# Summing an adjacency's rows: three pairs of chunks added on VectorE before TensorE, small work moved to GpSimd and ScalarE

## The edit

For graphs 2 to 7, VectorE adds chunks 0 and 1, 2 and 3, 4 and 5 of the adjacency into `pair_sum`, which lies in the columns of `w2_sb`; `degree_rows` then sums chunks 6 and 7 and the three pair sums, in that order. So w2 is loaded late, after the last row sum. The gate's bias of graphs 1 to 7 is added on GpSimd instead of VectorE. ScalarE copies `deg_rows` and scales `f_hom` of graphs 2 to 7, tile by tile. At the start x of graph 0 comes on SyncE's queue, and the first adjacency is issued behind it.

```diff
+        pair_sum = w2_sb[:, 0:PAIRS * N].rearrange("p (s n) -> p s n", s=PAIRS)      # PAIRS = 3
@@ sync
             sp.dma_start(w_raw[:, 0:GN + NE], weights).then_inc(w_loaded, 16)
+            load_rows(0, 0)
             load_turned(0, 0)
-            sp.wait_ge(w_loaded, 16)
+            sp.wait_ge(x_loaded[0], 16)
             load_adj_half(0)
...
             step(1, 1)
-            sp.dma_start(w2_sb[:, :], w2_t).then_inc(s_wexp, 16)
...
             step(B - 2, 0, nxt2=False, nxt3=False)
+            sp.wait_ge(deg_rows_summed, B - 1)
+            sp.dma_start(w2_sb[:, :], w2_t).then_inc(s_wexp, 16)
@@ gpsimd
+            def gate_bias(b, par):
+                pool.wait_ge(proj_read, T * (b + 1))
+                held()
+                g = proj_sb[:, par, :, 2 * D:GN]
+                pool.tensor_tensor(g, g, b_gate_sb[:, :].rearrange("p (o d) -> p o d", o=1).broadcast_to((P, T, D)),
+                                   ALU.add).then_inc(gate_biased, 1)
...
             with pool.Fori(1, B // 2 - 1) as i:
+                gate_bias(2 * i + 1, 1)
                 scatter(2 * i - 1, 1, i - 1, range(K * T))
+                gate_bias(2 * i + 2, 0)
                 scatter(2 * i, 0, i, range(K * T))
+            gate_bias(B - 1, 1)
@@ tensor, degree_rows
-                for c in range(T):
-                    if c % 2 == 0:
+                paired = 0 if isinstance(b, int) and b < 2 else PAIRS
+                parts = [c for c in range(T) if c >= 2 * paired] + [-1 - n for n in range(paired)]
+                for c in parts:
+                    if c < 0:
+                        pe.wait_ge(pairs_added, PAIRS * (b - 2) - c)
+                    if c >= 0 and c % 2 == 0:
                         pe.wait_ge(adj_loaded[par][c // 2], 16 * (r + 1))
+                    of = adj_sb[:, par, c * N:(c + 1) * N] if c >= 0 else pair_sum[:, -1 - c, :]
                     for j in range(QT):
...
@@ tensor, first_step (after the weights are centred) and step
+                keep_busy(2)
...
-                aggregate(b, par, 0, range(3, 6))
+                late = 2 if isinstance(b, int) and b == 1 else 0
+                aggregate(b, par, 0, range(3, 6 + late))
@@ scalar
+            def degree_rows_evac(b):
+                act.wait_ge(deg_rows_summed, b)
+                act.activation(deg_rows[:, :], deg_rows_ps, ACT.Copy).then_inc(deg_rows_ready, 1)
...
+            def scale_f_hom(b, par, h):
+                act.wait_ge(proj_read, T * b + (h + 1) * HALF)
+                act.wait_ge(roots_ready, b + 2)
+                if h == 1:
+                    act.wait_ge(f_hom_ready, 2 * b + 1)
+                for j in range(HALF):
+                    t = h * HALF + j
+                    m = act.activation(proj_sb[:, par, t, 0:D], proj_sb[:, par, t, 0:D], ACT.Copy,
+                                       scale=roots[:, 1 - par, DEG, t:t + 1])
+                m.then_inc(f_hom_ready, 1)
@@ scalar, step
                 hom_evac(b - 1, 1 - par, r - 1 + par, 1)
-                gate(b, par)
+                scale_f_hom(b, par, 1)
                 evac_next(0)
                 elu_exp(b - 1, 1 - par, 1)
+                gate(b, par)
                 evac_next(1)
-                turned_evac(b - 1)
+                turned_evac(b - 1, halves=range(0, 1))
+                degree_rows_evac(b + 1)
+                turned_evac(b - 1, halves=range(1, 2))
...
                 evac_next(5)
+                scale_f_hom(b + 1, 1 - par, 0)
@@ vector
+            def add_pair(b, par, r, n):
+                dve.wait_ge(adj_loaded[par][n], 16 * (r + 1))
+                dve.sem_inc(dve_waits, 1)
+                dve.tensor_tensor(pair_sum[:, n, :], adj_sb[:, par, 2 * n * N:(2 * n + 1) * N],
+                                  adj_sb[:, par, (2 * n + 1) * N:(2 * n + 2) * N], ALU.add).then_inc(pairs_added, 1)
@@ vector, step
-                gate_bias(b, par)
+                add_pair(b + 1, 1 - par, r + par, 0)
                 combine(b - 1, 1 - par, 1)
+                add_pair(b + 1, 1 - par, r + par, 1)
+                add_pair(b + 1, 1 - par, r + par, 2)
                 residual(b - 1, 1 - par, 1)
...
-                degree_rows(b + 1)
                 inverse_roots(b, par, range(DEG, VAR_X1 + 1))
-                scale_f_hom(b + 1, 1 - par, 0)
                 combine(b, par, 0)
...
-                scale_f_hom(b + 1, 1 - par, 1)
                 row_stats(b, par, range(0, HALF))
```

More of the change, by code:

```diff
@@ L80, in build @@
     QN = N // QT
+    PAIRS = 3
     GP = P // QT
@@ L234, in build @@
         deg_summed = sem("deg_summed")
+        pairs_added = sem("pairs_added")
         adj_0_loaded = [[sem(f"adj_0_loaded{q}") for q in range(QT)], adj_loaded[0]]
@@ L552, in pad_ids @@
                           base=K * TOK, channel_multiplier=1).then_inc(pads_ready, 1)
+            def gate_bias(b, par):
[4 more added lines that the diff above has]
+                                   ALU.add).then_inc(gate_biased, 1)
+            pool.wait_ge(s_const, 32)
+            pool.wait_ge(gate_biased, 1)
+            gate_bias(1, 1)
+            gate_bias(2, 0)
             scatter(0, 0, 0, range(K * T))
@@ L641, in degree_rows @@
                     pe.wait_ge(slots_ready, b - 2)
-                for c in range(T):
-                    if c % 2 == 0:
+                paired = 0 if isinstance(b, int) and b < 2 else PAIRS
[4 more added lines that the diff above has]
+                    if c >= 0 and c % 2 == 0:
                         pe.wait_ge(adj_loaded[par][c // 2], 16 * (r + 1))
+                    of = adj_sb[:, par, c * N:(c + 1) * N] if c >= 0 else pair_sum[:, -1 - c, :]
                     for j in range(QT):
-                        at = c * N + j * QN
-                        m = pe.matmul(deg_rows_ps[j * GP:(j + 1) * GP, :], ones_f[:, 0:GP], adj_sb[:, par, at:at + QN],
-                                      start=(c == 0), stop=(c == T - 1), skip_group_check=True)
+                        m = pe.matmul(deg_rows_ps[j * GP:(j + 1) * GP, :], ones_f[:, 0:GP], of[:, j * QN:(j + 1) * QN],
+                                      start=(c == 2 * paired), stop=(c == (-paired if paired else T - 1)),
+                                      skip_group_check=True)
                 m.then_inc(deg_rows_summed, 1)
@@ L801, in step @@
                 projected_next(2)
-                aggregate(b, par, 0, range(6, 7))
+                if not late:
+                    aggregate(b, par, 0, range(6, 7))
                 degree(b + 1)
@@ L805, in step @@
                 router_rows(b - 1)
-                aggregate(b, par, 0, range(7, T))
+                if not late:
+                    aggregate(b, par, 0, range(7, T))
                 router(b - 1)
@@ L1034, in first_step @@
             def first_step():
-                act.dma_start(x1[:, 0:TD], x[0, :, :]).then_inc(x_loaded[0], 16)
                 act.wait_ge(centring_ready, 1)
@@ L1047, in first_step @@
                 hom_evac(0, 0, 0, 0)
+                degree_rows_evac(1)
                 elu_exp(0, 0, 0)
@@ L1188, in x_stats @@
                 dve.wait_ge(x_stats_ready, b + 1)
-            def degree_rows(b):
-                dve.wait_ge(deg_rows_summed, b)
-                dve.tensor_copy(deg_rows[:, :], deg_rows_ps).then_inc(deg_rows_ready, 1)
             def inverse_roots(b, par, rows, parts=range(5)):
@@ L1513, in first_step @@
                 combine(0, 0, 0)
-                degree_rows(1)
                 inverse_roots(0, 0, range(DEG, VAR_X1))
@@ L1517, in first_step @@
                 residual(0, 0, 0)
-                scale_f_hom(1, 1, 1)
                 row_stats(0, 0, range(0, HALF))
```

## The program it belongs to

```python
x = x + gnn(layernorm(x), adj, W_t, b_t, W_h, theta)        # x 8x1024x128, adj 8x1024x1024
x = x + ffn(layernorm(x), Wg, bg, W1, b1, W2, b2)

def gnn(x, adj, W_t, b_t, W_h, theta):
    norm  = (sum(adj, axis=-1) + 1e-6) ** -0.5              # the degrees: row sums of adj
    f_hom = (x @ theta) * norm
    f_hom = (adj @ f_hom) * norm
    f_het = x @ W_h
    gate  = sigmoid(x @ W_t + b_t)
    return elu(gate * f_hom + (1 - gate) * f_het)
# ffn: scores = x @ Wg.T + bg, top 2 of 8, softmax; relu(x @ W1.T + b1) @ W2.T + b2 of both, weighted
```

## Where the time went without the edit

| what | us |
|---|---|
| median of 3 runs | 493.76 |
| the profiled execution: its own time / its span | 498.92 / 497.1 |
| busy in the span: PE / DVE / ACT / POOL | 474.4 / 343.9 / 266.6 / 265.6 |
| busy in 150 to 180 us: PE / DVE / ACT / POOL | 30.00 / 25.81 / 17.02 / 18.17 |
| the same stretch: share of the DMA engines, granted TensorE clock | 0.80, 1.00 |
| PE's longest waits up to 230 us: weights at the start; adjacency quarter; `deg_rows`; `picked_upto` | 2.1; 1.8; 1.1; 1.0 (2 times) |
| issue of w2 (2,048 KB) / its time to landing | at 72.17 / 12.4 |

### Profiler output for the unedited kernel

The page is one execution under the profiler, slowest core; times in us unless marked ns, Lnnn a source line. Parts: engine busy times, 40 slices in busy tenths (PEclk is TensorE's granted clock), DMA queues, the critical chain, the costliest instruction groups (busy, mean ns, idle before and its releaser), DMA issues.

```text
span 497.1 us, 15160 instructions
## 1 busy us (share of the span) xinstructions
PE 474.4 (95%) x4235; PEld 432.6 (87%) x4236; DVE 343.9 (69%) x1543; ACT 266.6 (54%) x807; POOL 265.6 (53%) x294
## 2 busy tenths in 40 slices
PE   7999999989999999999999999999999999999990
PEld 4788687868787888889999999989999999999990
DVE  3558797969888888987676764544555446777785
ACT  2252464646464737466566565555556555555550
POOL 3000007575675757577777777777554544545451
PEclk9999999999999999999999999999999999999995
DMA  7996389997879681397878888888777889899996
GB/s 258 393 416 267 129 307 351 328 392 246 308 242 332 212 315 49 100 322 187 233 211 242 244 229 212 246 238 232 206 216 197 219 259 311 267 313 306 332 320 227
DMA packets 72527, 129.43 MB, mean 260 GB/s; under 512 B 10544, under 2 KB 38960, under 8 KB 68768
## 3 DMA queue, kind: packets, MB, share of 16 engines
q1 hardware_dynamic: 60256, 105.58, 67.9%
q0 software_dynamic: 8416, 17.38, 9.7%
q10 hardware_dynamic: 3808, 5.90, 3.2%
HBM read 97.87 MB, written 22.56 MB: 242 GB/s over the span
## 4 chain that ended last, share of the span: by engine, by line
PE 78%; DVE 7%; DMA 7%; issue 4%; SPq 2%; POOL 1%; ACT 1%; DVEq 0%; POOLq 0%; ACTq 0%
PE bank L860 22%; PE bank L874 21%; PE bank L681 16%; PE bank L668 8%; PE bank L647 4%; PE bank L850 3%; DMA adj_sb<-in_adj_t 2%; DMA expert_out<-adj_sb 2%; POOL expert_out L566 1%; PE bank L595 1%; DMA adj_sb<-routed 1%; DMA w_raw<-in_weights 1%; PE bank L739 1%; DVE stats L1170 1%; PE bank L603 1%
## 5 line engine op out<-in xcount | busy, mean ns | idle before, releaser
L544 POOL DMA_INDIRECT routed<-payload,slot x128 | 130.9, 1023 | 131.2 <-DVE slot L1377 79.7
L566 POOL DMA_INDIRECT expert_out<-adj_sb x135 | 130.3, 965 | 89.6 <-ACT adj_sb L997 59.8
L860 PE MATMUL bank<-w_sb,adj_sb 128*128 x1080 | 143.6, 276 | 0.3 <-issue 0.2
L874 PE MATMUL bank<-adj_sb 128*128 128x128 f32 x1080 | 142.7, 275 | 0.0
L860 PEld LDWEIGHTS bank<-w_sb,adj_sb 128*128 128x128 f32 x1080 | 131.3, 192 | 1.4 <-issue 0.6
L874 PEld LDWEIGHTS bank<-adj_sb 128*128 128x128 f32 x1080 | 131.4, 192 | 0.0
L681 PEld LDWEIGHTS bank<-proj_sb,adj_sb 128*128 128x128 f32 x960 | 116.0, 192 | 15.2 <-issue 3.1
L681 PE MATMUL bank<-proj_sb,adj_sb 128*128 128x128 f32 x960 | 119.6, 276 | 0.2 <-DVE proj_sb L1241 0.2
L1596 DVE TENSOR_SCALAR adj_sb<-bank,adj_sb 128x128 f32<-128x128 f32 x270 | 82.3, 347 | 51.6 <-PE bank L874 48.4
L997 ACT ACTIVATE adj_sb<-adj_sb 128x128 f32<-128x128 f32 x135 | 54.3, 402 | 109.7 <-DVE adj_sb L1585 108.2
L1003 ACT ACTIVATE adj_sb<-bank,adj_sb 128x128 f32<-128x128 f32 x270 | 82.0, 353 | 0.2 <-PE bank L874 0.2
(11 more groups left out here) (154 smaller groups left out, 383.0 us busy)
## 6 DMA issues: line engine op xcount, KB each, us to landing
adj_sb<-in_w1b_t SPq DMA_DIRECT2D x135, 258.0 KB
adj_sb<-in_adj_t SPq DMA_DIRECT2D x28, 1024.0 KB, 7.0
adj_sb<-routed SPq DMA_DIRECT2D x135, 65.0 KB
adj_sb<-expert_out SPq DMA_DIRECT2D x14, 512.0 KB
x_t_sb<-in_x_t SPq DMA_DIRECT2D x8, 512.0 KB
adj_sb<-in_adj_t SPq DMA_DIRECT2D x8, 512.0 KB, 7.6
x<-z_sb SPq DMA_DIRECT2D x8, 512.0 KB, 4.6
x<-in_x SPq DMA_DIRECT2D x7, 512.0 KB, 8.2
```

Source lines behind the costliest of these rows:

```text
L544: pool.indirect_dma_start(routed[:, :], bass.IndirectOffsetOnAxis(ap=slot[:, par, k, t:t + 1], axis=0), payload[:, par, k, t, :], None).th ...
L566: pool.indirect_dma_start(expert_out[:, :], bass.IndirectOffsetOnAxis(ap=dest[:, s:s + 1], axis=0), y_out[:, s, :], None).then_inc(returne ...
L860: m = pe.matmul(bank[6 + (c + 1) % 2][:, 0:D], h_t[:, (c + 1) % 2, j * P:(j + 1) * P], w2_sb[:, cols(col + j * D, D)], start=(j == 0), sto ...
L874: m = pe.matmul(bank[2 * (c % 2) + half][:, j * P:(j + 1) * P], w1[:, (c + 1) % R, n * P:(n + 1) * P], rt_t[:, (c + 1) % 2, :], start=True ...
```

## Timing with the edit

The edit cost 0.54% of the run time.

The changed kernel takes 497.45 us (median of 19 runs, 495.26 to 499.82), the kernel before 494.23 us (19 runs, 493.41 to 497.48). The ratio is 1.0054, 95% interval 1.004 to 1.0069: slower by about 2.7 us, where 4.6 us less had been forecast.

What follows compares the result with a forecast made beforehand. The prediction took TensorE to set the time of the graph steps. Its terms summed as 8.1 + 1.5 - 2 - 3 = 4.6 us less, so 489.2 us, between 485.5 and 493.8.

Steps and rivals of the forecast that it cites:

- It loses that bias: VectorE in each graph step: the gate's bias, 1.22 us, comes off its work.
- It has some 4 us idle in 30, so it stays just under TensorE: VectorE in the graph steps, 25.81 us busy from 150 to 180 us: has room for about 0.6 us more a step.
- 0.6 us more a step: VectorE in the graph steps: three adds add 3.65 us; the bias (1.22), two scalings of 0.69 and a copy go.
- The new waiting: Graph steps, where the ranks already wait for VectorE: 0.3 us more waiting a step, 2 us in all.
- A step loses 1.35 us of TensorE's work, six steps 8.1 us: Row sums on TensorE: five operands instead of eight save 3 x 0.45 us a step.
- The last quarter comes up to 1.1 us late, 3 us over six steps: Adjacency chunks 6 and 7, now summed first: row sums wait 0.5 us on average, up to 1.1 us.
- Moving w2 relieves the quarter that took 11.53 us, 1.5 us more: Stretch at 72 us: without w2's 2,048 KB, a slow adjacency quarter's 1.8 us TensorE idle shrinks, saving about 1.5 us.
- The start is even: Kernel start: one more transfer on one queue, taken as neither gain nor loss.
- The way to the other side: Graph steps: transfers limit, last quarter 2 us late, six steps lose 0.7 us each, 497 us; slower by over 0.3%: 0.12.

## Afterwards

### Why the prediction was wrong

- **Main cause of the outcome.** The gate's bias on GpSimd made the kernel slower. Moved there in the kernel before, with no pair adds and only ScalarE's tanh set later beside it, it took the time from 496.21 to 500.15 us. In the changed kernel, the last graph's bias alone moved back to VectorE took the ratio to the kernel before from 1.0054 to 0.9981 (0.9955 to 1.0006), some 3.6 us, the same as all seven moved back. That is half of the 7.3 us between forecast and outcome. The other half is the saving that did not arrive: with the bias on VectorE all the rest of the change together (pair adds, ScalarE's new work, w2 late, the new start) gave 0.9981 (0.9958 to 1.0003), not clear of even, and those parts were not taken apart further. While GpSimd's 2.36 us add ran, a VectorE instruction of 0.17 us took 2.33 us; TensorE then waited 1.93 us for rows turned late and had a granted clock of 0.57 for the next 4 us. The last step thus took 19.59 us instead of 16.63. The Trainium skill, page "SBUF — State Buffer", section "Who interferes with whom", says that a VectorE instruction with two SBUF inputs contends with a GpSimd instruction that reads SBUF, one in a two-port mode with any, and that the first to come holds the shared port pair until it ends. The traces agree in the main: `place_k`, an elementwise product of two SBUF tiles, ended 0.16 us after GpSimd's add, and the statistics that read one tile kept their length (0.87 us for four) although the add had begun beneath them. Two points stay open. The instruction held to 2.33 us, `p_sum`, has a single SBUF input, and no trace shows in which mode it ran. And twice, in the kernel before with the bias on GpSimd, a product of two SBUF tiles began 0.50 and 0.66 us before GpSimd's add, while GpSimd still issued a scatter, and was held to the add's end all the same.
- **"It loses that bias", with no price on GpSimd.** This is the step that failed. The prediction took 1.22 us off VectorE for each bias and put nothing in its place. In the steady steps the add took 2.37 us on GpSimd and gave 0.77 us back to VectorE as a hold (`place_k` 1054 ns against 285), and in the last step 2.16 us. There the bias on VectorE had cost next to nothing, as its 1.20 us stood in a gap of 1.1 us in which VectorE waits for ScalarE's exponent. With the bias left out altogether, which is what the prediction's sum charged for it, the kernel took 490.2 us against 495.39 before, 4.8 us less and close to the 4.6 forecast. The nearness is in part luck, as the other terms came out otherwise than forecast (next points). It also lies 3.9 us below the kernel with all of the bias on VectorE, so that engine's own load counts as well.
- **"It has some 4 us idle in 30, so it stays just under TensorE."** Wrong. The idle time was not room for work at any place: in the kernel before, part of it is VectorE waiting in its own chain, 5.4 us for exponents in four waits and 3.8 us for the degrees from 60 to 180 us. With 0.6 us more a step by the sum, plus the hold, VectorE was busy for 27.87 us of the 30 from 150 to 180 us (25.81 before), the whole chain of a steady step turned to VectorE and the period stayed at 25.72 us (25.62 before). With the bias left out altogether, so that VectorE was held by nothing and still had the 0.6 us more, four steps averaged 25.05 us: even then only 0.6 of the 1.35 us came through. The new waiting was put at 0.3 us a step, 2 us in all; TensorE's waits for the turned rows and the ranks rose from 1.2 to 9.5 us, and fell to 2.5 us with the pair adds left out.
- **"A step loses 1.35 us of TensorE's work, six steps 8.1 us."** Nearly right as work: the row sums' busy time fell by 6.8 us from 20 to 200 us (25.8 to 19.0). Wrong as time: it was turned into the waits above. With the pairs left out the ratio was 1.0024 and with them 1.0054, two values not clear of each other, so beside GpSimd's bias no gain from the pairs reached the end. What they give with the bias on VectorE was not measured by itself.
- **"The last quarter comes up to 1.1 us late, 3 us over six steps."** Not in the changed kernel's own trace, where no row sum of the paired graphs waited for a transfer, but in its four variants that kept the pairs (bias on VectorE, old start, last bias on VectorE, no bias): 4.0, 2.6, 2.4 and 1.7 us in three waits each. The variant without pairs had none. The size was fair; why the changed kernel's own execution had none is not shown.
- **"Moving w2 relieves the quarter that took 11.53 us, 1.5 us more."** Not settled. The wait was absent from the changed kernel's trace, but the four variants above, which all load w2 late, waited for quarters too, and their waits can't be told apart into these two causes. The 1.8 us were a single wait of one execution, itself 4.7 us over its kernel's median, and so no term to count on.
- **"The start is even."** Right: with the old start put back the ratio was 1.0063 (1.0042 to 1.0085) against 1.0054. The weights' product began at 3.48 us instead of 5.65, and TensorE then waited for the first adjacency's quarters; the second half's row sums began at 24.68 us instead of 24.13.
- **The way to the other side** was named as transfers holding the steps, with 497 us. The kernel did end on that side, and the nearness of 497.45 us to this number is luck: VectorE's pair adds idled 0.2 us in all before they began, no paired row sum waited for a quarter, and what held the kernel was VectorE's own load and GpSimd's add.

### What to carry to other kernels

Work moved to an idle engine is to be priced three times: its own length there (2.36 us for 1.22), what it holds on the engine that it was to relieve, and whether its old place was a gap that cost nothing. The end of a pipelined loop, where the next step's work no longer covers a delay, is to be priced by itself: in the changed kernel one move of seven made the whole loss. An engine's idle share is room only for work that falls into its waits: the bias of the last graph fitted into one of 1.1 us, while the pair adds, set ahead of results that TensorE waits for, pushed those back.

### What the runs showed of the hardware

- A VectorE instruction's length can be set by GpSimd: 0.17 us became 2.33 us, and 285 ns became 1054 ns on average, each ending within 0.2 us of GpSimd's add of 2.37 us. Which one is hit depends on when GpSimd starts: `p_sum` in the changed kernel, a product two instructions behind it (2.31 us) without the pairs. One that began 0.66 us before the add was held for 3.07 us, to the add's end.
- The same elementwise add of 128x1024 float32 took 1.22 us on VectorE and 2.36 us on GpSimd. The Trainium skill, page "GPSIMD Engine Reference", section "3.1 Elementwise — side-by-side cycle accounting", states a ratio of 1.96 for 2,048 elements; the trace's 1.94, for 1,024 elements a partition, agrees.
- The granted clock fell after some waits of about 2 us and not after others. It was 0.57 behind the 1.93 us wait of the changed kernel and 0.65 from 208 to 212 us with the old start, but 1.00 behind a 1.8 us wait without the pairs and even behind the 3.0 us wait of the kernel before with GpSimd's bias. It also fell to 0.71 from 15 to 20 us in the changed kernel and to 0.66 with the bias left out, in both after waits for the first adjacency. What tells these apart was not tested.
